# Laying out attention stacks by on-chip transfers in place of selection matmuls

## What was changed

The selection matrix, its load, `stacks` and `stack_taken` are taken out. The parts of one stream now lie in one tensor, and both stacks in another; for each of the six slots SyncE issues one transfer from SBUF to SBUF that moves one part of q and one of k to their rows. The two slots that no transfer writes are set ahead (`fill`: zeros for q, ones for k), for stream 0 by VectorE and for stream 1 by GpSimd. Steps stand in another order on all engines, and the filler products in other places and numbers.

```diff
-STACKED = 2
-STACKS = PAIRS // STACKED
+PLACES = dict(enumerate(zip(Q_SLOTS, K_SLOTS)))
+PLACED = 16 * len(PLACES)
 ORDER = {
-    "sync": """x_load.0 x_load.1 shift0.0 shift1.0 shift2.0 ...
+    "sync": """x_load.0 x_load.1 place0.0 place1.0 place3.0 place4.0 place2.0 place5.0 place0.1 place1.1 shift0.0 place3.1 shift1.0
+place4.1 place2.1 place5.1 shift2.0 shift0.1 shift1.1 shift2.1 store.0 store.1""",
...
 WARM = {
-    "start": (20, 0), "ln1_T": (8, 2), "lev0": (1, 0), "ln2_T": (14, 3), "lev4": (0, 2), "lev128": (0, 5), "f1_out": (4,
-    1), "f1_routed": (0, 6), "ln3_T": (2, 5), "oT": (0, 1), "wo": (0, 6), "ln4_T": (0, 1), "f2_routed": (0, 6), "f2_ghT":
-    (0, 15), "f2_out": (0, 1), "lev2": (0, 4), "lev32": (0, 1), "lev16": (0, 1),
+    "start": (35, 0), "ln1_T": (0, 1), "vo": (1, 0), "lev0": (1, 2), "lev1": (0, 16), "lev2": (0, 3), "lev8": (2, 0),
+    "y": (1, 3), "ln2_T": (1, 0), "f1_ghT": (0, 1), "f1_out": (3, 3), "ln3_T": (3, 6), "bq": (1, 0), "bk": (1, 0), "bv":
+    (6, 5), "wo": (0, 2), "ln4_T": (0, 10), "f2_routed": (0, 4), "f2_ghT": (0, 1),
 }
...
+        parts = each("parts", [P, 2, len(PARTS), T], BF16)
...
-        q_stack, k_stack = each("q_stack", [P, PAIRS, T], BF16), each("k_stack", [P, PAIRS, T], BF16)
+        stack = each("stack", [P, PAIRS, 2, T], BF16)
+        q_stack, k_stack = ([stack[c][:, :, i, :] for c in range(STREAMS)] for i in range(2))
...
+        def fill(engine):
+            def step(at):
+                engine.memset(q_stack[at.c].bitcast(F32), 0.0).then_inc(filled[at.c].sem, 1)
+                engine.memset(k_stack[at.c].bitcast(F32), TWO_ONES).then_inc(filled[at.c].sem, 1)
+            return step
+
+        def place(engine, slot):
+            q_part, k_part = (PARTS.index(part) for part in PLACES[slot])
+            def step(at):
+                both = parts[at.c]
+                engine.wait_ge(filled[at.c].sem, 2)
+                for t, part in zip("qk", PLACES[slot]):
+                    done = {"hi": hi_done, "mid": mid_done, "lo": lo_done}[part]
+                    engine.wait_ge(done[t].sem, at(done[t]))
+                source = bass.AP(tensor=both, offset=q_part * T,
+                                 ap=[[2 * len(PARTS) * T, P], [(len(PARTS) + k_part - q_part) * T, 2], [1, T]])
+                engine.dma_start(stack[at.c][slot::SLOTS, :, :, :], source).then_inc(placed[at.c].sem, 16)
+            return step
...
-                    sp.dma_start(select_bits[:, :], dram["select"]).then_inc(select_loaded.sem, 16)
...
-            def stack_taken(u):
...
-            def stacks(u):
...
             def max_scores(n):
...
-                    if n % (2 * STACKED) == 0:
-                        pe.wait_ge(stack_out.sem, at(stack_out, n // STACKED + 2))
+                        pe.wait_ge(placed[c].sem, PLACED)
```

More of the change, by code:

```diff
@@ L41 @@
 LN_EPS, GATE_EPS = 1e-5, 1e-6
+PARTS = ["hi", "mid", "lo"]
 Q_SLOTS = ["hi", "hi", "hi", "mid", "mid", "lo"]
 K_SLOTS = ["hi", "mid", "lo", "hi", "mid", "hi"]
-PARTS = ["hi", "mid", "lo"]
-STACKED = 2
-STACKS = PAIRS // STACKED
+PLACES = dict(enumerate(zip(Q_SLOTS, K_SLOTS)))
+PLACED = 16 * len(PLACES)
+TWO_ONES = float(np.array([0x3F803F80], np.uint32).view(np.float32)[0])
 SHIFT_SLOT, SHIFT_STEP = 6, 32
@@ L54 @@
 ORDER = {
[L55 to L84, removed]
@@ L85 @@
-max15.0 max0.1 max1.1 max2.1 max3.1 max4.1 max5.1 max6.1 max7.1 norm0.0 max8.1 max9.1 norm1.0 max10.1 max11.1 max12.1 x3.0
-ln4_stats.0 max13.1 max14.1 ln4_norm.0 max15.1 norm0.1 f2_max.0 f2_rank.0 norm1.1 f2_weigh.0 f2_gh.0 x3.1 ln4_stats.1
-ln4_norm.1 x4.0 f2_max.1 f2_rank.1 f2_weigh.1 f2_gh.1 x4.1""",
+    "sync": """x_load.0 x_load.1 place0.0 place1.0 place3.0 place4.0 place2.0 place5.0 place0.1 place1.1 shift0.0 place3.1 shift1.0
+place4.1 place2.1 place5.1 shift2.0 shift0.1 shift1.1 shift2.1 store.0 store.1""",
+    "gpsimd": """ln1_rstd.0 fill.1 xb.0 ln1_rstd.1 tot1.0 tot2.0 tot4.0 tot8.0 tot16.0 xb.1 tot32.0 tot1.1 tot2.1 tot4.1 x1b.0 ln2_rstd.0
@@ new lines @@
+tot8.1 tot16.1 tot32.1 x1b.1 ln2_rstd.1 ln3_rstd.0 rot_q.0 rest_q.0 lo_q.0 ln3_rstd.1 rot_q.1 rest_q.1 shift0.0 shift1.0
+lo_q.1 shift2.0 shift0.1 shift1.1 shift2.1 x2b.0 x2b.1 ln4_rstd.0 x3b.0 x3b.1 ln4_rstd.1""",
+    "scalar": """ln1_norm.0 ln1_xT.0 tk.0 tg.0 q_out.0 ln1_norm.1 vo_out.0 scale1.0 scale2.0 ln1_xT.1 scale4.0 scale8.0 q_out.1 tk.1
+scale16.0 tg.1 scale32.0 scale64.0 att.0 scale1.1 scale2.1 scale4.1 scale8.1 ln2_norm.0 scale16.1 ln2_xT.0 scale32.1
+f1_exp.0 scale64.1 att.1 f1_ghT_out.0 ln2_norm.1 ln2_xT.1 f1_exp.1 ln3_norm.0 ln3_xT.0 f1_ghT_out.1 hi_q.0 hi_k.0
@@ new lines @@
+mid_q.0 mid_k.0 ln3_norm.1 ln3_xT.1 hi_q.1 hi_k.1 mid_q.1 mid_k.1 shift0.0 shift1.0 score0.0 score1.0 score2.0 score3.0
+score4.0 score5.0 score6.0 take0.0 score7.0 shift2.0 take1.0 score8.0 score9.0 score10.0 score11.0 score12.0 score13.0
+score14.0 take2.0 score15.0 shift0.1 take3.0 score0.1 score1.1 score2.1 score3.1 shift1.1 score4.1 score5.1 oT_out.0
+take0.1 score6.1 score7.1 shift2.1 score8.1 score9.1 score10.1 score11.1 take1.1 score12.1 score13.1 score14.1 take2.1
+score15.1 ln4_norm.0 take3.1 ln4_xT.0 f2_exp.0 oT_out.1 ln4_norm.1 ln4_xT.1 f2_exp.1 f2_ghT_out.0 f2_ghT_out.1""",
+    "tensor": """ln1_T.0 zk.0 zg.0 q.0 vo.0 lev0.0 ln1_T.1 lev1.0 lev2.0 v.0 q.1 zk.1 zg.1 lev4.0 lev8.0 lev0.1 lev16.0 lev32.0 lev64.0
@@ new lines @@
+lev128.0 y.0 v.1 lev1.1 lev2.1 ln2_T.0 lev4.1 f1_routed.0 lev8.1 lev16.1 lev32.1 lev64.1 lev128.1 y.1 f1_ghT.0 f1_base.0
+f1_out.0 ln2_T.1 f1_routed.1 ln3_T.0 bk.0 bq.0 bqs.0 bks.0 f1_ghT.1 f1_base.1 f1_out.1 bv.0 ln3_T.1 bq.1 bqs.1 bk.1
+bks.1 max0.0 max1.0 max2.0 max3.0 bv.1 max4.0 max5.0 max6.0 max7.0 shift0.0 max8.0 max9.0 shift1.0 max10.0 max11.0
+score0.0 score1.0 score2.0 max12.0 score3.0 max13.0 max14.0 score4.0 score5.0 score6.0 max15.0 av0.0 max0.1 score7.0
+max1.1 shift2.0 max2.1 max3.1 av1.0 max4.1 max5.1 score8.0 score9.0 score10.0 strips0.0 score11.0 max6.1 max7.1
@@ new lines @@
+score12.0 score13.0 score14.0 av2.0 score15.0 max8.1 max9.1 shift0.1 av3.0 max10.1 max11.1 strips1.0 score0.1 score1.1
+max12.1 max13.1 score2.1 oT.0 score3.1 shift1.1 score4.1 score5.1 max14.1 max15.1 av0.1 score6.1 score7.1 score8.1
+shift2.1 score9.1 score10.1 wo.0 score11.1 av1.1 score12.1 score13.1 score14.1 av2.1 score15.1 strips0.1 av3.1 ln4_T.0
+strips1.1 f2_routed.0 oT.1 wo.1 ln4_T.1 f2_routed.1 f2_ghT.0 f2_base.0 f2_base.1 f2_out.0 f2_ghT.1 f2_out.1""",
+    "vector": """fill.0 ln1_stats.0 ln1_norm.0 ln1_stats.1 k.0 ln1_norm.1 g.0 qm.0 scale1.0 diag.0 scale2.0 scale4.0 scale8.0 keep1.0
@@ new lines @@
+v_out.0 keep2.0 scale16.0 k.1 keep4.0 keep8.0 scale32.0 g.1 scale64.0 qm.1 att.0 scale1.1 diag.1 scale2.1 x1.0
+ln2_stats.0 scale4.1 scale8.1 ln2_norm.0 keep1.1 keep2.1 v_out.1 scale16.1 keep4.1 scale32.1 f1_max.0 scale64.1 keep8.1
+f1_rank.0 att.1 f1_weigh.0 x1.1 f1_gh.0 ln2_stats.1 ln2_norm.1 x2.0 ln3_stats.0 f1_max.1 ln3_norm.0 f1_rank.1 f1_weigh.1
+f1_gh.1 rope_q.0 rope_k.0 rot_k.0 x2.1 rest_k.0 ln3_stats.1 lo_k.0 bv_out.0 ln3_norm.1 rope_q.1 rope_k.1 max0.0 max1.0
+rot_k.1 max2.0 max3.0 rest_k.1 max4.0 max5.0 max6.0 max7.0 bv_out.1 max8.0 max9.0 lo_k.1 max10.0 max11.0 max12.0 max13.0
@@ L88 @@
+clear.0 max14.0 max15.0 max0.1 max1.1 max2.1 max3.1 max4.1 max5.1 norm0.0 max6.1 max7.1 max8.1 max9.1 max10.1 max11.1
+norm1.0 max12.1 max13.1 max14.1 max15.1 x3.0 ln4_stats.0 norm0.1 ln4_norm.0 norm1.1 f2_max.0 f2_rank.0 x3.1 ln4_stats.1
+ln4_norm.1 f2_weigh.0 f2_gh.0 f2_max.1 f2_rank.1 f2_weigh.1 f2_gh.1 x4.0 x4.1""",
 }
@@ L160, in build @@
         zeros = sb("zeros", [P, max(T, WARM_COLUMNS)], BF16)
-        select_bits = sb("select", list(dram["select"].shape), U16)
-        select = select_bits[:, :].bitcast(BF16).rearrange("p (t i n r) -> p t i n r", t=2, i=len(PARTS), n=PAIRS)
         x_in = each("x_in", [P, TILES, P])
@@ L186, in build @@
                 ("rden", [P, TILES]), ("gh", [P, TILES, P]), ("ghT", [P, T]))} for c in range(STREAMS)]
-        rot = {t: {n: each(f"rot_{t}_{n}", [P, T], BF16 if n in ("hi", "mid", "lo") else F32)
-                   for n in ("c", "s", "r", "rest", "hi", "mid", "lo")} for t in "qk"}
-        q_stack, k_stack = each("q_stack", [P, PAIRS, T], BF16), each("k_stack", [P, PAIRS, T], BF16)
+        rot = {t: {n: each(f"rot_{t}_{n}", [P, T]) for n in ("c", "s", "r", "rest")} for t in "qk"}
+        parts = each("parts", [P, 2, len(PARTS), T], BF16)
+        for i, t in enumerate("qk"):
+            for n, part in enumerate(PARTS):
+                rot[t][part] = [parts[c][:, i, n, :] for c in range(STREAMS)]
+        stack = each("stack", [P, PAIRS, 2, T], BF16)
+        q_stack, k_stack = ([stack[c][:, :, i, :] for c in range(STREAMS)] for i in range(2))
         v_ones = each("v_ones", [P, TILES, HEADS, HD + 1])
@@ L210, in build @@
         post = [gen[0], p_max[0]]
-        stack_bank = [[gen[0], p_o], [gen[0], gen[1]]]
         def pre_bank(n):
@@ L230, in build @@
         set_up, cleared = signal("set_up", 0), signal("cleared", 0)
```

(35 more changed lines are left out.)

## The program it belongs to

```python
x = x + gated_linear_attention(_layernorm(x))
x = x + ffn(_layernorm(x))
# softmax attention, 16 heads of 8
q = apply_rope((h @ Wq.T + bq).reshape(B, T, 16, 8))
k = apply_rope((h @ Wk.T + bk).reshape(B, T, 16, 8))
scores = einsum('bthd,bshd->bhts', q, k) / sqrt(8)
out = einsum('bhts,bshd->bthd', softmax(scores), v).reshape(B, T, C)
x = x + out @ Wo.T + bo
x = x + ffn(_layernorm(x))
```

## The kernel as it stood

| | before |
|---|---|
| time, median of 3 runs | 105.41 us (105.41 to 105.57) |
| the profiled execution's own time | 105.25 us |
| its span, slowest core (core 4) | 103.5 us (all cores 101.1 to 103.5) |
| busy TensorE / VectorE / ScalarE / GpSimd | 85.5 / 65.3 / 53.8 / 23.6 us |
| granted clock of TensorE, 40 to 46 us | 0.72 |
| busy ScalarE and VectorE, 60 to 70 us | 8.13 and 7.71 of 10 us |

### Its profile

How to read it: one execution, slowest core, us unless ns; L and a number is a source line. 1 busy time by engine, 2 the same in 40 slices (tenths; PEclk the granted TensorE clock), 3 DMA queues, 4 the chain that set the end, 5 groups by cost and what they waited for, 6 DMA issues and landing times.

```text
span 103.5 us, 2049 instructions; the slowest of 8 cores (101.1 to 103.5 us)
## 1 busy us (share of the span) xinstructions
PE 85.5 (83%) x735; PEld 58.1 (56%) x735; DVE 65.3 (63%) x201; ACT 53.8 (52%) x127; POOL 23.6 (23%) x59
## 2 busy tenths in 40 slices
PE   5989999969976964999999987896998876587760
PEld 4768797948753843776666633343463333365540
DVE  0165899889886995077795595785299103673630
ACT  3228485164234144427958698496479857123110
POOL 1025826240034174023404002010022400022000
PEclk9999999999999998599999999999999999999997
DMA  1928999100000000000000000000000000000101
GB/s 22 219 64 166 259 289 310 65 0 0 6 3 0 0 0 0 0 0 0 6 0 3 3 0 3 10 0 3 0 0 2 6 2 0 0 0 20 37 0 51
DMA packets 1906, 4.01 MB, mean 39 GB/s; under 512 B 168, under 2 KB 1384, under 8 KB 1640
## 3 DMA queue, kind: packets, MB, share of 16 engines
q1 hardware_dynamic: 1608, 3.35, 11.7%
q10 hardware_dynamic: 288, 0.53, 2.3%
HBM read 3.58 MB, written 0.26 MB: 37 GB/s over the span
## 4 chain that ended last, share of the span: by engine, by line
PE 48%; DVE 18%; POOL 6%; issue 6%; ACT 6%; POOLq 1%; DVEq 0%
PE gen L802 9%; PE p_o L891 6%; PE p_max L826 5%; DVE neg_max L1183 5%; ACT prob L530 3%; PE p_o L802 3%; DVE ln_xn L963 3%; POOL ln_rstd L344 3%; POOL tot L376 2%; PE p_score L558 2%; PE p_max L598 2%; PE p_turn L905 2%; DVE x L974 2%; PE p_turn L849 2%; PE p_score L872 1%
## 5 line engine op out<-in xcount | busy, mean ns | idle before, releaser
L1183 DVE TENSOR_REDUCE neg_max<-p_max 128x2 f32<-128x512 f32 x32 | 20.7, 686 | 7.7 <-PE p_max L826 7.6
L530 ACT ACTIVATE prob<-p_score 128x512 f32<-128x512 f32 x22 | 12.1, 594 | 0.0
L826 PE MATMUL p_max<-k_stack,q_stack 64*128 64x256 bf16 x64 | 9.8, 273 | 1.3 <-DVE neg_max L1183 1.1
L344 POOL TENSOR_TENSOR ln_rstd<-ln_v,minus_half 128x2 f32<-128x2 f32 x8 | 6.2, 774 | 19.5 <-DVE ln_v L952 19.4
L891 PE MATMUL p_o<-prob,v_ones 128*9 128x256 f32 x128 | 8.4, 379 | 2.1 <-ACT prob L530 1.9
L471 ACT ACTIVATE gated<-gated 128x256 f32<-128x256 f32 x14 | 5.9, 422 | 4.2 <-DVE gated L1033 2.9
L511 ACT ACTIVATE q_stack<-gen 128x512 bf16<-128x512 f32 x8 | 4.8, 595 | 5.6 <-PE gen L802 5.4
L558 PE MATMUL gen<-zeros 128*128 128x256 bf16 x31 | 6.5, 390 | 1.1 <-DVE zeros L932 1.1
L872 PE MATMUL p_score<-q_stack,k_stack 64*128 64x256 bf16 x44 | 6.8, 272 | 0.5 <-ACT prob L530 0.5
L449 ACT ACTIVATE ln_xn<-ln_xc,ln_rstd 128x128 f32<-128x128 f32 x8 | 3.2, 400 | 7.4 <-POOL ln_rstd L344 7.2
L558 PE MATMUL p_score<-zeros 128*128 128x256 bf16 x46 | 6.8, 273 | 0.0
(11 more groups left out here) (229 smaller groups left out, 206.0 us busy)
## 6 DMA issues: line engine op xcount, KB each, us to landing
select<-in_select SPq DMA_DIRECT2D x1, 1536.0 KB, 12.4
late<-in_late SPq DMA_DIRECT2D x1, 1062.5 KB, 8.4
early<-in_early ACTq DMA_DIRECT2D x1, 257.5 KB, 4.0
x_in<-in_x SPq DMA_DIRECT2D x2, 128.0 KB, 4.8
values<-in_values ACTq DMA_DIRECT2D x1, 256.0 KB, 5.4
out<-x SPq DMA_DIRECT2D x2, 128.0 KB, 1.9
masks<-in_masks SPq DMA_DIRECT2D x1, 128.0 KB, 2.0
q_stack<-shift_rows SPq DMA_DIRECT2D x4, 4.0 KB
```

Source lines behind the costliest of these rows:

```text
L344: pool.tensor_tensor(m["rstd"][:, :], m["v"][:, :], minus_half[:, :], ALU.pow).then_inc(s["rstd_done"].sem, 1)
L530: act.activation(prob[:, n % BATCH, :, :], p_score[head % 3][:, 0, :].rearrange("p (a t) -> p a t", a=2), ACT.Exp, scale=float(HD) ** -0.5 ...
L826: mm = pe.matmul(p_max[use % 2][:, 0, a * T:(a + 1) * T], q_stack[c][rows, p, a * P:(a + 1) * P], k_stack[c][rows, p, :], start=True, stop ...
L1183: dve.tensor_reduce(neg_max[:, at.c, :, half, n // 2], p_max[use % 2][:, 0, :].rearrange("p (a s) -> p a s", a=TILES), X, ALU.max, negate= ...
```

## On the chip

Faster: a run takes 5.1% less time than it did.

| | before | after |
|---|---|---|
| time, median | 105.41 us (105.16 to 105.57) | 100.88 us (99.68 to 101.68) |
| ratio, 95% interval | | 0.9488 (0.9407 to 0.9569) |
| profiled execution, slowest core's span | 103.5 us | 99.7 us |
| busy TensorE / VectorE / ScalarE / GpSimd | 85.5 / 65.3 / 53.8 / 23.6 us | 80.0 / 67.1 / 43.9 / 25.2 us |

What follows compares the result with a forecast made beforehand. It took the second attention's exponentials on ScalarE, 24 us at four fifths busy, as 30 us from 51, so the last ends near 81 in place of 87.0, the rest unchanged: 105.4 - 6 = 99.4 us, between 96.0 and 103.0.

Steps and rivals of the forecast that it cites:

- the second of the two effects: Between stream 0's maxima: 96 selection products, about 11 us of TensorE, and ScalarE's copy of each product all go.
- The first maximum comes about 2.5 us earlier: Start of the second attention: transfers replace the selection products ahead of the first maximum product, at 46.52 us before.
- The forecast landing: Last of stream 0's six stack transfers lands at 43.5 to 44 us, four having gone ahead of the last parts.
- The first exponential 7 us behind the first maximum: Second attention: the first exponential was estimated 7 us behind the first maximum, at 51 us.
- 30 us of exponentials: Second attention: ScalarE's 24 us of exponentials and other copies, at four fifths busy, take 30 us, ending near 81.
- The 16.5 us behind it I leave: From the last exponential's end to the kernel's end: 16.5 us, taken as unchanged.
- The fillers and step orders of the first half within 1 us either way: First half of the kernel: changed filler products and step orders were taken as worth within 1 us either way.
- The way to slower: Six transfers in series at 4.8 us, from 37 to 66 us, give about 111 us; chance of slower 0.08.

## Looking back

### Why the prediction was right in its sum and wrong in several of its steps

The forecast was 99.4 us, 96.0 to 103.0; measured were 100.88 us, ratio 0.9488 (0.9407 to 0.9569). The main cause is the second of the two effects that the forecast named: the selection products and their copies no longer hold TensorE and ScalarE while stream 0's maxima run, so the exponentials start sooner. On two like cores the first exponential came 13.4 us behind the first maximum product before and 8.5 us after. With the selection products and copies kept under the new orders and fillers it was 13.8 us, with just TensorE's 96 products put back into the changed kernel, as products with zeros, 11.0 us, and with just ScalarE's sixteen copies put back 9.95 us. So both loads count, TensorE's the more. By the device time the products cost 2.2 us between the quickest runs and 3.0 us by the medians (103.86 us), the copies 1.3% (ratio 0.9613); the kernel that keeps both took 103.43 us.

That the sum came so near is in part luck. It let the exponentials end 6 us sooner, at 81 in place of 87.0 us; on the like cores they ended 6.1 us sooner, but at 78.8 in place of 84.9. The forecast started from the page's core, which had lost 2 us to its clock, and then made the stretch from first maximum to first exponential too short and the exponentials too long; these errors cancel.

**"The first maximum comes about 2.5 us earlier": wrong.** It came at 44.40 us before and 44.39 us after on the like cores. The step compared with 46.52 us, which was the start on the page's core: that core ran at a granted clock of 0.72 from 40 to 46 us, and lost 1.7 of its 2.1 us there. At full clock the selection products of the first pairs take as long from the last part to the first product (4.1 us) as the way by transfer does (4.2 us). The forecast landing, 43.5 to 44 us, stood about 3 us behind the last part; TensorE's wait for the last transfer ended 4.2 us behind it, at 44.39. Nor would an earlier landing have brought much, since stream 1's projections held TensorE until 44.09.

**"The first exponential 7 us behind the first maximum": right in kind, short in size.** It was 8.5 us on the best core and 10.0 on the slowest (47.48 to 57.52 us). But the prediction had no row of this stretch in the kernel before, which was 13.4 us; the 4.9 us between them, not an earlier start, carry most of the gain.

**"30 us of exponentials": too long.** They took 25.9 us after and 27.1 before. A busy share of four fifths from 60 to 70 us was read as the stage's rate; the stage's own first and last row would have given 27. Two effects hide in the small change. At the full clock the new orders shorten this stage to 24.3 us, with the selection products still in place; the changed kernel's core falls to a clock of 0.50 from 52 to 56 us, and with more fillers, at clock 1.00, the stage took 24.4 us.

**"The 16.5 us behind it I leave": right.** 16.4 us on the like cores, before and after.

**"The fillers and step orders of the first half within 1 us either way": right on the like cores, wrong on the slowest; and the orders behind the first half were given no term.** Stream 0's parts were whole at 40.29 us before and 40.20 us after on the like cores, but at 40.73 and 42.71 us on the slowest. What was left out weighs more. With the transfers under the old orders and fillers the kernel took 110.47 us, 4.8% slower than before; with the new orders and the old fillers 102.43 us. Without the transfers the new orders and fillers brought 1.8%. The transfers are a gain only under orders that fit them. In the old ones, the trace shows three losses: on the quickest core the parts were whole 1.4 us later (41.66 us); SyncE's list put stream 1's last transfers behind two shift transfers, 6 us after their data was ready, while TensorE's list had that stream's first maximum among the scores; and the clock stood at 0.50 from 48 to 64 us. How much each of them cost was not tried, nor were the orders of one half exchanged alone.

**The clock was left out of the forecast.** Selection products had kept TensorE busy (6.00 of 6 us from 40 to 46 us on the like core before); without them it has gaps. On the slowest core after it was busy 1.83 of 3 us from 43 to 46 us, and then ran at 1.2 GHz from 46 to 52 us. The best core, at a mean of 0.964, had a span of 95.2 us, the slowest, at 0.914, 99.7 us. Of these 4.5 us, 2.5 were lost ahead of the stacks: 0.8 with an input that landed later (first statistics at 5.18 against 4.37 us), the rest where the clock stood at 0.50 from 36 to 38 us. With more fillers in the gaps, two thirds of the core readings were back at 0.99 or more, with spans of 94.6 to 95.6 us. So part of the gain was given back through the slowest core; how much of the device time is left open, since that kernel's ratio of 0.9415 (0.9329 to 0.9501) overlaps with 0.9488 (0.9407 to 0.9569). The Trainium skill, "TensorE: Matmul & The Clock Gate", section "HAM oscillation — how this bites in real kernels", describes a kernel whose waits for transfers between groups of products let the clock fall again and again. The trace of the slowest core agrees: 0.50 stands behind the gap ahead of the first maximum, and again from 56 to 60 us behind one in which TensorE was busy 2.55 of 4 us. On the best core a gap of nearly the same size (1.89 of 3 us busy from 43 to 46 us) was followed by 1.00 up to 52 us, and by 0.50 only then; so the gap alone does not tell when the clock falls.

**The way to slower** that the forecast named was six transfers one behind another at 4.8 us each. They landed in 2.4 us each and overlapped, with 0.55 us of SyncE's queue for each issue. A slower kernel was near all the same, by another way: that of the old orders.

### What to carry to other kernels

Before a start is called "earlier", compare it on cores at the same granted clock; the page's core is the slowest one, and here 1.7 of its 2.1 us of delay fell where its clock was at 0.72. Cut a stage at its own first and last row, and ask of each stretch between whether the change shortens it; here one stretch of 13.4 us held 4.9 of the 6.1 us that a like core gained. A transfer that replaces work of an engine can leave that engine with gaps, as here ahead of the first maximum: look at the place of its issue in the queue, at what stands behind its wait in the consumer's list, and at the clock in the gap.

### What the runs showed of the hardware that was not expected

- A transfer of 128 KB from SBUF to SBUF in pieces of 512 bytes landed 2.3 to 2.4 us after its issue on the best core of the changed kernel, and took about 0.55 us of SyncE's queue; the same amount stored to DRAM took 1.8 us.
- Products with zeros raised the granted clock about as far as the selection products do: 96 of them brought it from 0.89 to 0.965 in the changed kernel's readings to 0.94 to 1.00 (0.95 to 1.00 with the selection products under the same orders), and the kernel was still slower for them, by 2.2 us between the quickest runs and 3.0 us by the medians.
